# An attention layer on one core: two heads per step on row halves, operands split in the projection, input transposed by the host

## The diff under test

- The host hands in a transposed copy of x; the projection splits it as loaded, and the transposes go. The weights pass through one buffer.
- q and k are split as they leave the projection, and high and low parts are stored. The attention stage loads them for two heads at once, head 0 on rows 0 to 63 and head 1 on rows 64 to 127.
- A step is two heads and 128 query rows (512 steps in all). Scores are three terms of 64 rows for each head, heads in alternation, into one buffer per head.
- In a step TensorE does the scores of step t+3, and for each head its turning and then a quarter of a mixing. A mixing covers two steps.

```diff
+TERMS = ((0, 0), (0, 1), (1, 0))
+QH, QL, KH, KL = 0, 1, 2, 3
+    ROUND = 2
+    ROUNDS = BATCH // ROUND
+    QK_ITEMS, V_ITEMS = 2 * PAIRS, QT // 2
+    PER_HALF = QK_ITEMS + V_ITEMS
+    ITEMS = 2 * PER_HALF
     BANKS = 8
+    QK_RING, V_RING = 4, 2
...
+            def load_w(n, w):
+                if n:
+                    sp.wait_ge(w_lo_done, n)
+                sp.dma_start(w_raw[:, :, :], w.rearrange("(k p) n -> p k n", p=P)).then_inc(w_in, 16)
...
-                    until(pe, emptied, b, ITEMS, t - BANKS + 1)
-                    for k in range(KD):
-                        last = nc.tensor.transpose(bank[t][:, k * P:(k + 1) * P], x_in[:, t, k * P:(k + 1) * P],
-                                                   ident[:, :])
-                    last.then_inc(filled, 1)
...
+            x, w = (xt_hi, xt_lo), (w_hi, w_lo)
+
+            def batch(r, par):
+                for n in range(ITEMS):
+                    half, qk, tile = kind(n)
+                    if n % PER_HALF == 0:
+                        until(pe, x_split, r, 2 * ROUND, 2 * par + half + 1)
+                    if r is 0 and par == 0 and half == 0 and n in (0, PAIRS, QK_ITEMS):
+                        pe.wait_ge(w_lo_done, 1 + n // PAIRS)
+                    until(pe, emptied, r, ROUND * ITEMS, par * ITEMS + n - BANKS + 1)
+                    out = bank[n % BANKS][:, :]
+                    if qk:
+                        which, pair = qk
+                        product(out, lambda i, j, k: (w[i][:, which, k, pair * P:(pair + 1) * P],
+                                                      x[j][:, par, k, half * HALF:(half + 1) * HALF]))
+                    else:
+                        product(out, lambda i, j, k: (x[i][:, par, k, tile * P:(tile + 1) * P], w[j][:, 2, k, :]))
+
+            all_batches(pe, batch)
...
+            def high(r, par, n):
...
+                nc.scalar.activation(out_qk[:, m % QK_RING, 0, :], bank[n % BANKS][:, :], ACT.Identity,
+                                     bias=bias_qk[:, which, pair:pair + 1]).then_inc(high_done, 1)
...
+            def empty(r, par, n):
+                half, qk, tile = kind(n)
+                if qk:
+                    which, pair = qk
+                    m = qk_count(n)
+                    until(dve, high_done, r, ROUND * 2 * QK_ITEMS, par * 2 * QK_ITEMS + m + 1)
+                    nc.vector.scalar_tensor_tensor(out=out_qk[:, m % QK_RING, 1, :], in0=bank[n % BANKS][:, :],
+                                                   scalar=bias_qk[:, which, pair:pair + 1],
+                                                   in1=out_qk[:, m % QK_RING, 0, :].bitcast(F32),
+                                                   op0=ALU.add, op1=ALU.subtract).then_inc(emptied, 1)
...
+    FIRST, LAST = 0, BATCH - 1
+    STEPS = PAIRS * QT
+    TILES = 2 * STEPS
+    UNIT = 2
+    PARTS = 4
+    UNITS = STEPS // UNIT
+    PU = QT // UNIT
+    CH = UNIT * P
     AHEAD = 3
     TAIL = 16
-    CH = UNIT // 2 * P
-    WO_SLOTS = (17, 25)
     RING = 4
-
-
-    LOAD_HEAD, K_HI, K_LO, Q_HI, Q_LO = -13, -9, -7, -8, -7
+    Z_RING = 4
+    WO_SLOT = 8
...
     def out_slot(o):
-        return (o // QT + 1) * BT + 11 * (o % QT) // 8
+        return o // QT * STEPS + 30 + 11 * (o % QT) // 7
...
+            def load_qk(r, g):
+                until(sp, scored, r, STEPS, (g - 1) * QT)
                 sp.nop(nofuse=True)
-                b, rows = r * ROUND + h // HEADS, slice(h % HEADS * HD, (h % HEADS + 1) * HD)
-                where = slice(b, b + 1) if isinstance(b, int) else bass.ds(b, 1)
-                for dst, which, done in ((k_raw, 1, k_in), (q_raw, 0, q_in)):
-                    for n in range(2):
-                        sp.dma_start(dst[n * HD:(n + 1) * HD, :],
-                                     qk_all[where, which, rows, :].rearrange("o p n -> p (o n)")).then_inc(done, 16)
-            def load_v(r, pair):
-                until(sp, mixed_done, r, UNITS, (pair - 1) * 4)
+                sp.dma_start(qk[:, g % 2, :, :].bitcast(F32),
+                             qk_all[one(r + g // PAIRS), g % PAIRS, :, :, :].rearrange("o p w n -> p (o w) n")
+                             ).then_inc(qk_in[g % 2], 16)
+
...
             def scores(r, t):
-                h, q = t // QT, t % QT
-                buf = h % 2
+                g, q = t // QT, t % QT
                 if q == 0:
-                    until(pe, k_split, r, ALL_HEADS, h + 1)
-                    until(pe, q_split, r, ALL_HEADS, h + 1)
-
-                until(pe, masked, r, TILES, t - 1)
-                for n, k in enumerate((k_hi, k_lo)):
-                    for half in range(2):
-                        cols = slice(half * HALF, (half + 1) * HALF)
-                        last = nc.tensor.matmul(score[t % 2][:, cols], q_stack[:, buf, q * P:(q + 1) * P],
-                                                k[:, buf, cols], start=n == 0, stop=n == 1)
+                    until(pe, qk_in[g % 2], r, PAIRS // 2 * 16, (g // 2 + 1) * 16)
+                until(pe, masked, r, TILES, 2 * t)
+                for half in range(2):
+                    cols = slice(half * HALF, (half + 1) * HALF)
+                    for n, (a, b) in enumerate(TERMS):
+                        for head in range(2):
+                            rows = slice(head * HD, (head + 1) * HD)
+                            last = nc.tensor.matmul(score[head][:, cols],
+                                                    qk[rows, g % 2, QH + a, q * P:(q + 1) * P],
+                                                    qk[rows, g % 2, KH + b, cols],
+                                                    start=n == 0, stop=n == len(TERMS) - 1)
                 last.then_inc(scored, 1)
...
+            def turn(r, t, head):
+                m = 2 * t + head
+                until(pe, normed, r, TILES, m + 1)
                 for half in range(2):
-                    until(pe, kept[half], r, TILES, t)
+                    until(pe, kept[half], r, TILES, m)
                     for n in range(4):
                         k = half * 4 + n
                         last = nc.tensor.transpose(turned[half][:, n * P:(n + 1) * P],
-                                                   prob[:, t % RING, k * P:(k + 1) * P], ident[:, :])
+                                                   prob[:, t % RING, head, k * P:(k + 1) * P], ident[:, :])
                     last.then_inc(transposed, 1)
             def mix(r, u, part):
-                h = u * UNIT // QT
-                pair = h // 2
+                g = u // PU
                 if part == 0:
-                    if u % 4 == 0:
-                        until(pe, v_in[pair % 2], r, ALL_PAIRS // 2 * 16, (pair // 2 + 1) * 16)
+                    if u % PU == 0:
+                        until(pe, v_in[g % 2], r, PAIRS // 2 * 16, (g // 2 + 1) * 16)
                     for half in range(2):
-                        until(pe, kept[half], r, TILES, (u + 1) * UNIT)
+                        until(pe, kept[half], r, TILES, (u + 1) * 2 * UNIT)
                     until(pe, att_done, r, UNITS, u)
                 for k in range(QT // PARTS * part, QT // PARTS * (part + 1)):
-                    for n in range(2):
-                        chunk = n if h % 2 == 0 else 1 - n
-                        last = nc.tensor.matmul(mixed[n * HD:(n + 1) * HD, 0:CH],
-                                                v_pair[:, pair % 2, k, h % 2 * HD:(h % 2 + 1) * HD],
-                                                prob_t[:, u % 2, k, chunk, :], start=k == 0, stop=k == QT - 1)
+                    for head in range(2):
+                        rows = slice(head * HD, (head + 1) * HD)
+                        last = nc.tensor.matmul(mixed[rows, 0:CH], v_pair[:, g % 2, k, rows],
+                                                prob_t[:, u % 2, k, head, :], start=k == 0, stop=k == QT - 1)
                 if part == PARTS - 1:
                     last.then_inc(mixed_done, 1)
...
-                u, step = t // UNIT - 1, UNIT // PARTS
-                if there(r, t + AHEAD, TILES):
+                u = t // UNIT - 1
+                if there(r, t + AHEAD, STEPS):
                     scores(r, t + AHEAD)
-                if t % step == step - 1 and there(r, u, UNITS):
-                    mix(r, u, t % UNIT // step)
-                if t >= 0 and there(r, t, TILES):
-                    turn(r, t)
+                for head in range(2):
+                    if t >= 0 and there(r, t, STEPS):
+                        turn(r, t, head)
+                    if there(r, u, UNITS):
+                        mix(r, u, t % UNIT * 2 + head)
                 for o in outs_of(r, t):
                     project_out(r, o)
 
             rounds(pe, slot)
...
+            def mask_and_max(r, t, head):
+                q = t % QT
+                if head == 0:
+                    if r is FIRST and t < QT:
+                        first_mask(t)
```

(229 more changed lines are left out.)

437 lines of the change are left out of this document (163 added, 274 removed).

## The program it belongs to

```python
q = (x @ Wq + bq).reshape(bs, n, 8, 64)          # bs = 16, n = 1024; k and v in the same way
logits = einsum('bqhd,bkhd->bhqk', q, k) / sqrt(64)
logits = where(adj > 0, logits, -1e9)
attn = softmax(logits, axis=-1)
out = einsum('bhqk,bkhd->bqhd', attn, v).reshape(bs, n, 512) @ Wo + bo
y = x + relu(out)
result = (y - mean(y)) / sqrt(var(y) + 1e-5)     # over the 512 columns
```

## Baseline

| | |
|---|---|
| time, median of 3 runs | 4526.6 us (4525.93 to 4526.73) |
| span of the profiled execution (its own time) | 4522.7 us |
| TensorE matmul busy / weight load busy | 4423.0 us (98%) / 3331.3 us (74%) |
| VectorE, ScalarE, GpSimd busy | 68%, 51%, 46% |
| granted TensorE clock, mean | 0.997 |
| 0 to 1000 us (projection): TensorE, VectorE busy | 989.27 us, 318.44 us |
| 2000 to 2428 us (attention): TensorE, VectorE, ScalarE, GpSimd busy | 418.31, 345.05, 286.11, 263.93 us |
| tiles masked in these 428 us | 131 |
| spacing of the projection's matmuls (128x512) | 4 in 0.93 us |
| spacing of the mixing's matmuls (128x256), and mean of one | 16 in 1.88 us, 385 ns |
| an output projection, from its start to the next operation | 2410.62 to 2413.50 us |
| VectorE's four operations behind an output projection, mean | 689, 1248, 695 and 181 ns |

### Profiler output for the unedited kernel

The page is one execution under the profiler, slowest core; times in us unless marked ns, Lnnn a source line. Parts: engine busy times, 40 slices in busy tenths (PEclk is TensorE's granted clock), DMA queues, the critical chain, the costliest instruction groups (busy, mean ns, idle before and its releaser), DMA issues.

```text
span 4522.7 us, 82394 instructions
## 1 busy us (share of the span) xinstructions
PE 4423.0 (98%) x27136; PEld 3331.3 (74%) x27136; DVE 3059.4 (68%) x5774; ACT 2322.1 (51%) x3974; POOL 2060.2 (46%) x1927
## 2 busy tenths in 40 slices
PE   9999999999899999999999999999999999999998
PEld 7888888888577777777777777777777777777776
DVE  3233232332688787878877787888788877888886
ACT  1000000000575766767575767666675757575764
POOL 0000000000466666656665665666566656666654
PEclk9999999999999999999999999999999999999999
DMA  4233232332533233333333333333333333333231
GB/s 161 109 123 125 109 123 111 121 119 99 153 83 103 73 100 95 90 100 85 103 85 92 84 98 81 103 85 103 86 91 97 80 104 85 103 80 103 71 84 53
DMA packets 213081, 447.02 MB, mean 99 GB/s; under 512 B 20928, under 2 KB 86464, under 8 KB 212672
## 3 DMA queue, kind: packets, MB, share of 16 engines
q1 hardware_dynamic: 204752, 410.60, 30.9%
q0 software_dynamic: 7920, 31.46, 2.0%
HBM read 307.76 MB, written 134.22 MB: 98 GB/s over the span
## 4 chain that ended last, share of the span: by engine, by line
PE 52%; ACT 9%; DVE 7%; issue 5%; DMA 0%; ACTq 0%; POOL 0%; DVEq 0%; SPq 0%; POOLq 0%
PE mixed L604 16%; PE turned L585 15%; PE score L574 14%; PE outp L621 7%; ACT prob L670 4%; DVE prob_t L754 2%; ACT q_stack L660 2%; DVE q_stack L720 2%; ACT att_hi L688 2%; DVE z L775 1%; ACT prob_t L679 1%; DVE z L772 1%; DVE stats L779 1%; DVE prob L739 0%; DVE row_inv L746 0%
## 5 line engine op out<-in xcount | busy, mean ns | idle before, releaser
L519 POOL TENSOR_SCALAR prob<-prob,row_inv 128x1024 f32<-128x1024 f32 x1024 | 1241.5, 1215 | 973.8 <-DVE row_inv L746 963.5
L670 ACT ACTIVATE prob<-prob,neg_max 128x1024 f32<-128x1024 f32 x1024 | 1174.6, 1147 | 326.5 <-DVE neg_max L739 320.2
L739 DVE CUSTOM_DVE_ANT_0 prob<-score,mask 128x1024 f32<-128x1024 f32 x1024 | 1249.0, 1220 | 66.7 <-PE score L574 38.9
L585 PEld LDWEIGHTS turned<-ident,prob 128*128 128x128 f32 x8192 | 913.0, 141 | 354.2 <-issue 120.4
L585 PE MATMUL turned<-ident,prob 128*128 128x128 f32 x8192 | 1122.1, 277 | 50.8 <-DVE prob_t L754 38.2
L604 PE MATMUL mixed<-prob_t,v_pair 128*64 128x256 f32 x8192 | 997.0, 385 | 0.1
L679 ACT ACTIVATE prob_t<-turned 128x512 f32<-128x512 f32 x1024 | 611.9, 598 | 732.8 <-PE turned L585 711.2
L754 DVE COPY prob_t<-turned 128x512 f32<-128x512 f32 x1024 | 696.4, 680 | 394.2 <-PE turned L585 389.5
L604 PEld LDWEIGHTS mixed<-prob_t,v_pair 128*64 128x64 f32 x8192 | 542.4, 136 | 409.1 <-issue 186.7
L574 PE MATMUL score<-k_hi,q_stack 128*128 128x512 f32 x2048 | 714.9, 430 | 22.3 <-DVE q_stack L720 12.6
L574 PE MATMUL score<-k_lo,q_stack 128*128 128x512 f32 x2048 | 643.2, 395 | 0.0
(11 more groups left out here) (58 smaller groups left out, 4145.7 us busy)
## 6 DMA issues: line engine op xcount, KB each, us to landing
qk_all<-out_qk SPq DMA_DIRECT2D x128, 512.0 KB, 2.6
k_raw<-qk_all SPq DMA_DIRECT2D x256, 256.0 KB, 3.9
q_raw<-qk_all SPq DMA_DIRECT2D x256, 256.0 KB, 5.0
adj_in<-in_adj_dram SPq DMA_DIRECT2D x128, 512.0 KB, 5.7
v_all<-out_v SPq DMA_DIRECT2D x128, 256.0 KB, 2.0
v_pair<-v_all SPq DMA_DIRECT2D x64, 512.0 KB, 6.1
x_res<-in_x_dram SPq DMA_DIRECT2D x128, 256.0 KB, 2.8
out_dram<-z SPq DMA_DIRECT2D x128, 256.0 KB, 3.6
```

Source lines behind the costliest of these rows:

```text
L519: nc.gpsimd.tensor_scalar(prob[:, t % RING, :], prob[:, t % RING, :], row_inv[:, t % RING:t % RING + 1], 1.0, ALU.mult, ALU.mult).then_inc ...
L585: last = nc.tensor.transpose(turned[half][:, n * P:(n + 1) * P], prob[:, t % RING, k * P:(k + 1) * P], ident[:, :])
L670: nc.scalar.activation(prob[:, t % RING, :], prob[:, t % RING, :], ACT.Exp, bias=neg_max[:, t % RING:t % RING + 1], scale=-1.0, accum_out= ...
L739: nc.vector.tensor_tensor_reduce(out=prob[:, t % RING, :], in0=score[t % 2][:, :], in1=mask[:, j % 2, q, :], scale=-SCALE, scalar=3e38, op ...
```

## Expected

The prediction took TensorE's issue time to bound both stages: 4526.6 us, less 45 for the projection and a net 75 for attention (165 less, part returning as waits), gives about 4405 us, range 4290 to 4530.

## On the chip

New time over old: 1.0118, so slower.

The changed kernel takes 4580.24 us (4579.02 to 4581.59, 4 runs) beside 4526.32 us: ratio 1.0118, 95% interval 1.0104 to 1.0133. It is 54 us slower. The profiled execution took 4576.5 us.

What follows compares the result with a forecast made beforehand.

Steps and rivals of the forecast that it cites:

- 165 us less: Attention stage: steps of about 5.3 us instead of 5.62 us, 0.32 x 512, before waits that come back.
- TensorE bounds both stages: Projection and attention stages: TensorE busy 989 of 1000 us and 418 of 428 us, so its issue time counts.
- Projection, 45 us less: Projection stage: 56 us less without 32 transposes per batch, 10 us perhaps given back by loading weights through one buffer.
- Row halves at the same time, scores 1.6 us: Attention scores: 12 half-row matmuls overlap, six issue times of 0.233 us plus about 0.2 for entering, 1.6 instead of 2.1 us.
- The rival: Attention scores: row halves do not overlap, 1.4 us more per step or 700 us, near 5100 us; slower overall 0.21.
- Mixing in two pieces adds one more entry and exit, about 0.16 us. A step then takes about 5.3 us: Attention step on TensorE: splitting mixing costs about 0.16 us, cheaper scores still bring the step to about 5.3 us.
- the 0.2 us for entering the scores: Attention scores: about 0.2 us for entering, added to six issue times of 0.233 us.
- 190 us of waits, where the old order lost 100: Attention stage: second turning waits about 1.5 us for VectorE's first copy in eight steps per batch, 16 x 12 us.
- 2.8 us of VectorE's work behind an output projection: Attention step behind an output projection: VectorE begins with 2.8 us of normalisation work, delaying its first copy.
- Three quarters for "faster": Whole kernel: chance 0.75 of being faster, 0.04 the same, 0.21 slower.

## Afterwards

### Why the prediction was wrong

The forecast was 4405 us, with 4290 to 4530 as its range; 4580.24 us was measured, on the other side of 4526.3.

The main cause: the new order makes TensorE change the shape of its matmuls five times in every step of two heads, where a pair of tiles before had two changes, and each change costs 0.15 to 0.17 us. Scores on row halves, turning on the full array and mixing on column halves follow each other, where before scores and turning had one shape and only mixing stood out. In a variant with the same pieces in the same order but all of them on the full array (it leaves out half of the mixing and half of the score columns, and keeps the time of what TensorE streams about the same), a step took 5.02 instead of 5.67 us and the kernel 4282.15 us. Without waits, the streaming of a step comes to 4.86 us, so its five changes cost 0.81 us; for a pair of tiles before it comes to 5.32 of 5.62 us, so its two changes cost 0.30 us. The three more changes thus cost about 0.5 us per step, 260 us in all, and the scores' two issue times less save 0.47 us, 239 us in all. So the steady steps are a little longer in all, where 165 us less was forecast. The rest is waits and edges: pieces of the attention stage that took longer than their median lost about 155 us, where it was about 105 before, and the output projections, now between mixing and scores, took 25 us more. That is more than the 55.6 us that the projection stage gave.

The Trainium skill, "TensorEngine Tiling (Array Packing)", section Key Properties, says "Mode switching requires drain". The runs agree that a change costs time, 0.15 to 0.17 us here; that the time is a drain, no trace shows.

Point by point:

- **TensorE bounds both stages**: right. In the changed kernel, too, VectorE waits for scores in the steady steps.
- **Projection, 45 us less**: right; the first scores came 55.6 us earlier. TensorE's gap between the two stages stayed (12.62 us before, 11.30 us after, which ended with the landing of q and k).
- **Row halves at the same time, scores 1.6 us**: right; 1.60 us, twelve matmuls 0.133 us apart. The rival, halves one after another with 2.9 us or more at full clock, did not happen.
- **"Mixing in two pieces adds one more entry and exit, about 0.16 us. A step then takes about 5.3 us"**: the step that failed. Its 0.16 us was right for a piece that is split (with the quarters merged again, a step took 5.50 us, 0.17 less), and so were the 0.2 us for entering the scores. But it left both turnings at their old 0.79 and 0.84 us. They became dearer, since no neighbour of a turning has its shape any more: 1.02 us each. A step takes 5.67 us, 0.37 more than forecast: 0.37 x 512 = 190 us, more than the whole error of 175 us.
- **190 us of waits, where the old order lost 100**: the sum came out not far off, 155 us beside about 105, but partly by luck. The wait that the forecast named, the second turning behind an output projection, was real but small: with a step's mixing in one piece ahead of the second turning, about 45 us of such waits disappeared. It was priced with 2.8 us of VectorE's work behind an output projection; the same four operations took 2.3 us after the change. The largest part was not named: the 13 stops between the loop's passes made TensorE wait 47 us, and the pieces behind them ran at the slower clock. With two batches per pass the kernel was 38.7 us faster for 7 stops less, 5.5 us each, which makes about 70 us for all 13 (an estimate).
- **Three quarters for "faster"**: too much for a step estimated 0.3 us shorter by an overlap that no row had shown for row halves, with a price of a change read at one kind of boundary only.

The order of the quarters alone decides the sign: with both quarters of a step's mixing between the two turnings, and all else of the change kept, the kernel took 4430.75 us, 2.1% less than before (ratio 0.9793, 0.9776 to 0.9809). About 80 of its 149.5 us are one change of shape less per step, some 20 us the turnings in front of an output projection, some 45 us the second turnings' waits. This order together with two batches per pass was not run.

### What to carry to other kernels

Before packing matmuls into halves of the array, count how often the order changes shape, and price each change from the rows: the same group of instructions start to start, next to a neighbour of its own shape and next to one of another. Here a gain of 0.47 us per step was eaten by three more changes. Put work of one shape together, as long as the copies behind it keep up; and look at what stands next to a loop's end, since an engine that stops there stops the rest if it has no slack.

### What was not expected of the hardware

- A change between matmuls on the full array, on half of its columns and on half of its rows cost 0.15 to 0.17 us, beside groups of 0.8 to 1.9 us. It is not shown as idle time of TensorE: in the changed kernel's step from 2500.45 to 2506.12 us, with five changes, TensorE is busy for all of the 5.67 us.
- VectorE stopped for about 3.2 us between two passes of the attention loop (13 stops, 41.5 us; 6 stops, 19.4 us with half the passes). Before the change ScalarE did (5 stops, 10.5 us) and TensorE (5 stops, 6.9 us). What an engine does in that time, the traces don't show.
- VectorE's sum with two operands from SBUF took 0.69 us on all 128 occasions after the change; before, the same operation took up to 2.62 us, 1.22 us on average. In 30 cases it started while GpSimd's subtraction for k ran and took 2.27 to 2.62 us; in 30 it started while GpSimd divided by the sum and took 1.06 to 1.44 us; in the other 68 it took 0.69 us, 14 of them beside GpSimd's making of a mask. The change took the subtraction away. From the timeline before, GpSimd:

```profile
2414.11 2.39 POOL L526 TENSOR_TENSOR k_lo<-k_raw,k_hi 128x1024 fp32r<-128x1024 f32 x1
```

  and VectorE:

```profile
2414.43 2.62 DVE L775 SCALAR_TENSOR_TENSOR z<-z,x_res 128x512 f32<-128x512 f32 x1
```

  The Trainium skill, "GPSIMD Engine Reference", section Specifications, names contention of GpSimd with VectorE's instructions that have two SBUF inputs; the trace agrees for the subtraction and the division, and shows none beside the making of masks. No run took the subtraction away by itself.
